# The values' product one pair of tiles later in each beat of a recurrent attention kernel

## The chip, the cores and the metric

The kernel runs on one core of a Trainium2 chip. The metric is the device time of one launch in microseconds (us), as the median of several runs. TensorE (PE) multiplies matrices, VectorE (DVE) and ScalarE (ACT) read the products from PSUM, GpSimd (POOL) does slow elementwise work, and SyncE's queue (SP) starts the DMAs. Each engine works through its own list of instructions in order and waits on semaphores.

## The reference

Sixteen sequences of 512 rows by 128 features are normalised. Each goes through attention over itself with 16 heads of size 8 ("own"), then its output attends over two past states of 256 rows each ("past"), and a gate mixes both. A feed-forward block of width 384 gives a factor, and the product is added to the input.

```python
xn = layernorm(x)
q, k, v = (split_heads(xn @ W + b) for W, b in ((Wq, bq), (Wk, bk), (Wv, bv)))
output = merge_heads(softmax(q @ k.T * SCALE) @ v) @ Wo + bo
rq = split_heads(output @ Wrq + brq)
rk, rv = (split_heads(past_states @ W + b) for W, b in ((Wrk, brk), (Wrv, brv)))
recursive = merge_heads(softmax(rq @ rk.T * SCALE) @ rv).mean(over the two past states)
gate = sigmoid(concat(output, recursive) @ Wg + bg)
s = output * (1 - gate) + recursive * gate
h = silu(xn @ w_gate.T) * (xn @ w_up.T)
return x + s * silu(h @ w_down.T)
```

## The kernel before

The work is cut into stages: the own attention and the past attention of each of the 16 sequences, 32 stages in all. A stage has 64 tiles of 128 x 512 scores, taken four to a beat, so it has 16 beats. A softmax needs the maximum of each row before the exponential, and the kernel gets it by computing the scores twice, in two orientations: once for the maxima (bank MX, `maxima_tile`, line 784) and, one stage later, once for the exponentials (bank SC, `score_tile`, line 806). In a slot of 16 beats the maxima of one stage and the scores of the stage before it are interleaved tile by tile. Odd slots score an own stage and even slots a past stage, so two slots, a pair, repeat with 32 beats. Here the beats are numbered 0 to 15 within a slot, and "odd 7" is beat 7 of an odd slot.

On TensorE `run` writes the order of a beat. Four pairs of tiles, MX0 and SC0 to MX3 and SC3, stand in it; a pair works on the two halves of the array's rows side by side. After the second pair stands the values' product of the preceding beat, `weigh_values` at line 823: four products of the probabilities with the values, accumulated over 8 beats (own) or 4 beats (past) into one PSUM bank, CT. At the end of the beat stands a small product, one of the projections, of the feed-forward block's or of the transposes (bank Z; `small_task`, lines 678 to 764), which the slot's table names for that beat.

What TensorE waits for is written into the same functions. MX and SC are rings of three banks: the maxima tile n waits until VectorE has reduced tile n - 3, and the score tile n until ScalarE has made the exponential of tile n - 3. In two places of a stage, tiles 57 and 59, the ring takes the second oldest bank (`SECOND_OLDEST`), so tile 57 waits for tile 55. The maxima run four beats behind the scores (`LAG`), so tile 57 of the maxima stands in beat 2 of a slot and tile 57 of the scores in beat 14; each is the second tile of its beat. The values' product waits for the fourth exponential of the preceding beat (`exp_done`), since it reads its four tiles of probabilities.

VectorE takes four reductions a beat, R0 to R3 (line 974, each 128 x 512). The small product of the preceding beat, where it is one of the feed-forward block (lines 1013, 1017, 1022), comes after R0 or after R1, and three times in a pair a reciprocal of the softmax's sums (line 1027) follows R3. ScalarE takes, in this order, the exponentials E0 and E1 (line 869), the eviction of CT into U where the preceding beat closed a group (line 880: `take_contexts`, twice in an own stage and four times in a past one, 96 in all), E2 and E3, and its part of the beat's small product. The eviction waits for the last of the group's products (`beats_done`).

Evictions stand in beats 0 and 8 of odd slots and in beats 0, 4, 8 and 12 of even ones. In the last slot there are maxima in the first four beats only, and the values' product stands there behind the fourth pair from then on.

Of the kernel before, what the change touches and what calls it, by code (L numbers as in the profile page):

```python
# [67 lines left out]
def stage(kind, n):  # L68

    if kind == "own":  # L70
        return n if n in (0, 1, 2) else 2 * n - 2 if n == BATCH - 1 else 2 * n - 1
    return 2 * n + 3 if n in (0, BATCH - 3) else 2 * n + 1 if n == BATCH - 1 else 2 * n + 2
# [239 lines left out]
def build(nc, x, xT, past, weights, columns, rows, w_gate, w_up, w_down, out):  # L312
    with ExitStack() as ctx:
# [147 lines left out]
        def order(task):  # L461

            name, _, n = task.rpartition(" ")
            return (name, int(n)) if n.isdigit() else (task, 0)
# [12 lines left out]
        def part_before(name, i, beat):  # L477

            k = beat.index((name, i))
            return beat[k - 1] if k and order(beat[k - 1][0])[0] == order(name)[0] and beat[k - 1][1] == i else None  # L480
# [183 lines left out]
        def _(pe):  # L664
# [6 lines left out]
            def keep_busy(n):  # L671

                for _ in range(n):
                    nc.tensor.matmul(CT[:, 0:128], ident[:], ident[:], start=True, stop=True)
# [93 lines left out]
            def maxima_tile(kind, i, s, beat, j):  # L768

                group, st = divmod(beat, ST)  # L770
                u = MAXIMA_ORDER[j]
                n, pos, rows = QUAD * beat + j, 2 * group + u // 2, slice(STACK * (u % 2), STACK * (u % 2) + STACK)
                qs, ks = (stack_q[i % 2], stack_k[i % 2]) if kind == "own" else (stack_rq[rq_buffer(i)], stack_rk)
                if n % (QUAD * ST) == 0:
                    for name in ("q", "k") if kind == "own" else ("rq",):
                        pe.wait_ge(stacked[name][group], 32 * (i + 1))
                    if kind == "past" and i == 0:
                        pe.wait_ge(past_stacked[group], 32)
                wide = maxima_bank(s, n)
                if wide is not None and n >= 2 * RING:  # L780
                    pe.wait_ge(max_taken, n - 2 * RING + 1)
                elif wide is None and in_ring(s, n) > 0:
                    pe.wait_ge(max_taken, in_ring(s, n))
                nc.tensor.matmul((MX[BANK[n]] if wide is None else (MX + SC)[wide])[:], qs[rows, pos, st * 128:(st + 1) * 128],  # L784
                                 ks[rows, pos, :], start=True, stop=True).then_inc(max_scored, 1)

            def score_tile(kind, i, s, beat, j):

                group, st = divmod(beat, ST)
                u = SCORES_ORDER[j]  # L790
                n, pos, rows = QUAD * beat + j, 2 * group + u // 2, slice(STACK * (u % 2), STACK * (u % 2) + STACK)
                qs, ks = (stack_q[i % 2], stack_k[i % 2]) if kind == "own" else (stack_rq[rq_buffer(i)], stack_rk)
                if n == 0:
                    pe.wait_ge(top_loaded[kind], MW[kind] * (32 * i + 16))
                if n == TILES // 2:
                    pe.wait_ge(top_loaded[kind], MW[kind] * (32 * i + 32))
                wide = score_bank(s, n)
                if s == 0 and n < RING:
                    pe.wait_ge(max_taken, TILES - FREED - RING + n + 1)
                if wide is not None and RING <= n - FREED < 2 * RING:  # L800
                    pe.wait_ge(max_taken, TILES * (s + 1))
                elif wide is not None and n - FREED >= 2 * RING:
                    pe.wait_ge(exp_done, TILES * s + (n - 2 * RING + 1))
                elif in_ring(s, n) > 0:
                    pe.wait_ge(exp_done, in_ring(s, n))
                nc.tensor.matmul((SC[BANK[n]] if wide is None else all_banks[wide])[:], ks[rows, pos, st * 128:(st + 1) * 128],  # L806
                                 qs[rows, pos, :], start=True, stop=True).then_inc(scored, 1)

            def weigh_values(kind, i, s, beat, U_before):

                group, st = divmod(beat, ST)
                vals = values[i % 2] if kind == "own" else past_values
                per = ST * GROUPS // UROUNDS[kind]
                pe.wait_ge(exp_done, (TILES * s + 4 * (beat + 1)))
                if beat == 0 and kind == "own":
                    pe.wait_ge(emptied["v"], 2 * i + 2)
                if beat == 0 and kind == "past" and i == 0:
                    pe.wait_ge(emptied["past v"], 1)
                if beat % per == 0 and U_before:
                    k0, v0 = U_before  # L820
                    pe.wait_ge(U_filled[k0], v0)
                for u in range(QUAD):
                    last = nc.tensor.matmul(CT[32 * u:32 * u + 32, :], vals[:, st, (FIRST_HEAD if kind == "own" else PAST_HEAD)[group] + u, :],  # L823
                                            probs[:, beat % PBUF, u, :], start=(beat % per == 0),
                                            stop=(beat % per == per - 1), skip_group_check=True)
                last.then_inc(beats_done, 1)

            def run(slots, before, pending, U_before):
                for k, slot in enumerate(slots):
                    E = slot.probs  # L830
                    for b in range(BEATS):
                        M = slot.maxima_of(b)
                        for j in range(QUAD):
                            if M:
                                maxima_tile(*M[0], stage(*M[0]), M[1], j)
                            if E:
                                score_tile(*E, stage(*E), b, j)
                            if j == (1 if M else 3) and pending:
                                kind, i, beat = pending
                                weigh_values(kind, i, stage(kind, i), beat, U_before)  # L840
                                per = BEATS // UROUNDS[kind]
                                if beat % per == per - 1:
                                    U_before = (kind, UROUNDS[kind] * i + (beat // per + 1))
                        for name, i in slot.small.get(b, ()):

                            small_task(name, i, None if before and before == part_before(name, i, slot.small[b]) else before)
                            before = (name, i)
                        if k < 2 and b in slot.small:
                            keep_busy(FILL if M else AFTER.get(order(slot.small[b][0][0])[0], 0))
                        elif k < 2 and M:  # L850
                            keep_busy(FILL)
                        pending = (*E, b) if E else None
# [3 lines left out]
            AFTER = {"xnT": 2, "q": 2, "k": 2, "v": 4, "past T": 2, "past k": 8}  # L856
            FILL = 5
            run(all_slots(), None, None, None)


# [396 lines left out]
```

## Time and profile before

| | us |
|---|---|
| median of 3 runs | 1534.99 (1534.24 to 1536.07) |
| the profiled execution | 1534.09 |
| its span, first to last instruction | 1532.3 |
| PE busy | 1464.3 (96%) |
| VectorE busy | 1377.2 (90%) |
| ScalarE busy | 1258.0 (82%) |
| GpSimd busy | 621.1 (41%) |

PE's busy time counts a matmul from its start to its modelled end, with those that overlap counted once, so two tiles side by side and a single one look alike. The start times of the instructions in the timeline are the better measure: what a beat takes is the distance from one values' product to the next.

### The profile page before, as it was taken

What the parts mean: (1) busy time and instruction counts of PE and PEld (TensorE: products, weight loads), DVE (VectorE), ACT (ScalarE), POOL (GpSimd) and SP (SyncE); (2) the same over time, 40 slices, a digit from 0 to 9 for tenths busy, and PEclk for the clock granted to TensorE, in tenths of its full rate; (3) what the DMA queues carried; (4) which work ended last, traced back from release to release, by engine and by line L of the source; (5) the groups of instructions that cost most, each with busy time, mean ns of one, the idle gap of its engine ahead of it and who ended that gap; (6) DMA issues with size and microseconds to landing.
All of it is one profiled execution on the core that took longest, in us unless ns stands there. A gap on an engine that the chain in (4) does not pass through costs nothing.

```text
span 1532.3 us, 28192 instructions
## 1 busy us (share of the span) xinstructions
PE 1464.3 (96%) x9680; PEld 435.1 (28%) x9680; DVE 1377.2 (90%) x2368; ACT 1258.0 (82%) x2585; POOL 621.1 (41%) x896
## 2 busy tenths in 40 slices
PE   7998999999999999999999999999999999999886
PEld 6522222222222222222222222222222222322222
DVE  6897999999999999999899999989999999999982
ACT  3386888888888888888888888888888889888886
POOL 4523424354433444453354443345443365302222
PEclk9999999999999999999999999999999999999998
DMA  6312533242433334243332524334243344213320
GB/s 139 74 37 65 105 91 87 68 95 73 104 86 95 87 89 99 68 108 89 87 80 82 112 72 98 91 88 86 76 102 85 95 89 116 63 39 81 90 73 31
DMA packets 128588, 130.09 MB, mean 85 GB/s; under 512 B 37056, under 2 KB 96576, under 8 KB 128448
## 3 DMA queue, kind: packets, MB, share of 16 engines
q1 hardware_dynamic: 128448, 128.31, 34.6%
q8 instruction: 78, 1.28, 0.3%
q14 instruction: 62, 0.51, 0.1%
HBM read 39.72 MB, written 34.01 MB: 48 GB/s over the span
## 4 chain that ended last, share of the span: by engine, by line
PE 72%; DVE 21%; ACT 3%; issue 2%; POOL 1%; SPq 1%; DMA 1%; ACTq 0%; POOLq 0%; DVEq 0%
PE CT L823 28%; PE MX L784 26%; DVE top_past L974 10%; DVE top_own L974 8%; PE Z L764 3%; PE Z L759 2%; ACT probs L869 2%; PE Z L761 1%; PE Z L750 1%; PE Z L756 1%; PE Z L752 1%; PE Z L736 1%; PE Z L739 1%; DVE hT L1017 1%; PE SC L806 1%
## 5 line engine op out<-in xcount | busy, mean ns | idle before, releaser
L869 ACT ACTIVATE probs<-SC 128x512 f32<-128x512 f32 x2024 | 1099.6, 605 | 179.2 <-PE SC L806 175.2
L974 DVE TENSOR_REDUCE top_own<-MX 128x1 f32<-128x512 f32 x1000 | 625.6, 682 | 66.8 <-PE MX L784 64.6
L974 DVE TENSOR_REDUCE top_past<-MX 128x2 f32<-128x512 f32 x1024 | 639.2, 683 | 38.4 <-PE MX L784 32.9
L784 PE MATMUL MX<-stack_k,stack_q 64*128 64x512 bf16 x1000 | 310.5, 383 | 19.1 <-DVE top_own L974 14.5
L806 PE MATMUL SC<-stack_q,stack_k 64*128 64x512 bf16 x1024 | 319.0, 382 | 0.3
L784 PE MATMUL MX<-stack_rk,stack_rq 64*128 64x512 bf16 x960 | 295.6, 382 | 9.6 <-DVE top_past L974 8.3
L806 PE MATMUL SC<-stack_rq,stack_rk 64*128 64x512 bf16 x960 | 300.0, 382 | 0.2
L823 PE MATMUL CT<-probs,past_values 128*32 128x512 f32 x2048 | 272.8, 605 | 7.6 <-ACT probs L869 4.8
L823 PE MATMUL CT<-probs,values 128*32 128x512 f32 x2048 | 273.6, 606 | 1.0
L1123 POOL CAST top_parts_own<-top_own 128x32 bf16<-128x32 f32 x32 | 6.7, 209 | 355.0 <-DVE top_own L974 354.9
L784 PEld LDWEIGHTS MX<-stack_k,stack_q 64*128 64x128 bf16 x1000 | 61.1, 94 | 309.4 <-DVE top_own L974 279.2
L784 PEld LDWEIGHTS MX<-stack_rk,stack_rq 64*128 64x128 bf16 x960 | 59.3, 93 | 298.3 <-DVE top_past L974 255.6
L1123 POOL CAST top_parts_past<-top_past 128x64 bf16<-128x64 f32 x32 | 7.6, 236 | 266.2 <-DVE top_past L974 266.2
L932 ACT ACTIVATE tanh_f<-Z 128x256 f32<-128x256 f32 x128 | 49.4, 389 | 42.7 <-PE Z L759 21.4
L761 PE MATMUL Z<-xnT,wffn 128*128 128x256 f32 x192 | 65.3, 424 | 4.0 <-DVE tanh_f L1013 2.2
L823 PEld LDWEIGHTS CT<-probs,past_values 128*32 128x32 f32 x2048 | 40.3, 108 | 100.2 <-ACT probs L869 80.7
L823 PEld LDWEIGHTS CT<-probs,values 128*32 128x32 f32 x2048 | 40.3, 108 | 99.0 <-ACT probs L869 78.6
L759 PE MATMUL Z<-xnT,wffn 128*128 128x256 f32 x192 | 65.6, 426 | 2.5 <-DVE hT L1017 0.6
L880 ACT ACTIVATE U<-CT 128x512 f32<-128x512 f32 x96 | 57.3, 597 | 12.5 <-PE CT L823 5.2
L806 PEld LDWEIGHTS SC<-stack_q,stack_k 64*128 64x128 bf16 x1024 | 64.6, 93 | 5.7 <-ACT probs L869 5.0
L806 PEld LDWEIGHTS SC<-stack_rq,stack_rk 64*128 64x128 bf16 x960 | 61.4, 93 | 5.5 <-ACT probs L869 4.7
L513 POOL TENSOR_TENSOR inv_past<-tanh_g,inv_past 128x512 f32<-128x512 f32 x15 | 19.1, 1273 | 100.4 <-ACT tanh_g L929 100.4
(148 smaller groups left out, 1426.2 us busy)
## 6 DMA issues: line engine op xcount, KB each, us to landing
u_d<-U SPq DMA_DIRECT2D x92, 256.0 KB, 3.2
stack_q<-parts_q SPq DMA_DIRECT2D x128, 128.0 KB, 3.2
stack_k<-parts_k SPq DMA_DIRECT2D x128, 128.0 KB, 3.3
stack_rq<-parts_rq SPq DMA_DIRECT2D x120, 128.0 KB, 3.3
ctx_past<-u_d SPq DMA_DIRECT2D x60, 128.0 KB
inv_past<-inv_d SPq DMA_DIRECT2D x60, 128.0 KB
x_in<-x SPq DMA_DIRECT2D x16, 256.0 KB, 3.9
g_d<-g_new SPq DMA_DIRECT2D x16, 256.0 KB, 3.7
```

The costliest lines, as they stand in the source:

```text
L513: ops.tensor_tensor(diff, tanh_g[:], diff, ALU.mult).then_inc(gated_steps, 1)
L736: last = nc.tensor.matmul(Zc, Wk, xnT[i % 2][:, columns], start=True, stop=True)
L759: last = nc.tensor.matmul(Zc, wffn[:, 0, n // 2 * 128:(n // 2 + 1) * 128], xnT[i % 2][:, columns], start=True, stop=True)
L761: last = nc.tensor.matmul(Zc, wffn[:, 1, n // 2 * 128:(n // 2 + 1) * 128], xnT[i % 2][:, columns], start=True, stop=True)
L764: last = nc.tensor.matmul(Zc, wffn[:, 2, b * 128:(b + 1) * 128], hT[:, b, columns], start=(b == 0), stop=(b == NB - 1))
L784: nc.tensor.matmul((MX[BANK[n]] if wide is None else (MX + SC)[wide])[:], qs[rows, pos, st * 128:(st + 1) * 128], ks[rows, pos, :], start= ...
L806: nc.tensor.matmul((SC[BANK[n]] if wide is None else all_banks[wide])[:], ks[rows, pos, st * 128:(st + 1) * 128], qs[rows, pos, :], start= ...
L823: last = nc.tensor.matmul(CT[32 * u:32 * u + 32, :], vals[:, st, (FIRST_HEAD if kind == "own" else PAST_HEAD)[group] + u, :], probs[:, bea ...
L869: nc.scalar.activation(probs[:, beat % PBUF, u, :], (SC[BANK[n]] if wide is None else all_banks[wide])[:], ACT.Exp, scale=SCALE).then_inc( ...
L880: nc.scalar.activation(U[:, n % 2, :], CT[:], ACT.Copy).then_inc(U_filled[kind], 1)
L932: nc.scalar.activation(tanh_f[:, columns], Zc, ACT.Tanh, scale=2.0 if kind == "ffn y" else 0.5).then_inc(tanh_done[kind], 1)
L974: nc.vector.tensor_reduce(top[kind][:, half, :, u % 2, c, st], (MX[BANK[n]] if maxima_bank(s, n) is None else (MX + SC)[maxima_bank(s, n)] ...
```

## The change

In beats that have maxima, the values' product of the preceding beat is issued after the third pair of tiles in place of the second. The condition around the small products moves them into the loop over the pairs at its last turn, which is the place where they stood. No instruction and no wait is added or removed, and the other engines' lists are untouched.

```diff
                             if E:
                                 score_tile(*E, stage(*E), b, j)
-                            if j == (1 if M else 3) and pending:
+                            if j == (2 if M else 3) and pending:
                                 kind, i, beat = pending
                                 weigh_values(kind, i, stage(kind, i), beat, U_before)
                                 per = BEATS // UROUNDS[kind]
                                 if beat % per == per - 1:
                                     U_before = (kind, UROUNDS[kind] * i + (beat // per + 1))
-                        for name, i in slot.small.get(b, ()):
-
-                            small_task(name, i, None if before and before == part_before(name, i, slot.small[b]) else before)
-                            before = (name, i)
+                            if j == 3:
+                                for name, i in slot.small.get(b, ()):
+
+                                    small_task(name, i, None if before and before == part_before(name, i, slot.small[b]) else before)
+                                    before = (name, i)
```

## Rows read from the trace of the kernel before

**Rows 1.** Busy time by engine in one pair: us, PE, PEld, DVE, ACT, POOL, clock, DMA.

```profile
526.42:617.35 90.93, 89.13 (x593) 24.98 (x591) 84.67 (x147) 77.98 (x162) 40.04 (x58) 1.00 0.37 89
```

**Rows 2.** Timeline of TensorE, an odd slot's beats 2 and 3: start, length, instruction, idle time.

```profile
578.23 1.06 PE L823 MATMUL CT<-probs,values 128*32 128x512 f32 x8
579.23 0.39 PE L784 MATMUL MX<-stack_k,stack_q 64*128 64x512 bf16 x1
...
579.46 0.38 PE L784 MATMUL MX<-stack_k,stack_q 64*128 64x512 bf16 x1
...
579.76 0.70 PE L734 MATMUL Z<-xnT,W 128*128 128x256 f32 x2
580.40 0.39 PE L784 MATMUL MX<-stack_k,stack_q 64*128 64x512 bf16 x1
...
580.62 0.38 PE L784 MATMUL MX<-stack_k,stack_q 64*128 64x512 bf16 x1
...
580.93 0.63 PE L823 MATMUL CT<-probs,values 128*32 128x512 f32 x3
```

**Rows 3.** Timeline of TensorE, even beat 15 into odd beat 0 (no small product).

```profile
569.79 1.06 PE L823 MATMUL CT<-probs,past_values 128*32 128x512 f32 x8
...
571.01 0.38 PE L784 MATMUL MX<-stack_k,stack_q 64*128 64x512 bf16 x1
...
571.23 0.38 PE L784 MATMUL MX<-stack_k,stack_q 64*128 64x512 bf16 x1
...
572.38 1.06 PE L823 MATMUL CT<-probs,past_values 128*32 128x512 f32 x8
```

**Rows 4.** Timeline of TensorE, an even slot's beats 12 to 14.

```profile
561.40 1.06 PE L823 MATMUL CT<-probs,past_values 128*32 128x512 f32 x8
...
564.16 1.06 PE L823 MATMUL CT<-probs,past_values 128*32 128x512 f32 x8
...
565.17 0.39 PE L806 MATMUL SC<-stack_rq,stack_rk 64*128 64x512 bf16 x1
...
566.76 0.39 PE L806 MATMUL SC<-stack_rq,stack_rk 64*128 64x512 bf16 x1
567.08 1.07 PE L823 MATMUL CT<-probs,past_values 128*32 128x512 f32 x8
```

**Rows 5.** Timeline of ScalarE, the same beats.

```profile
562.54 0.60 ACT L880 ACTIVATE U<-CT 128x512 f32<-128x512 f32 x1
563.03 1.08 ACT L869 ACTIVATE probs<-SC 128x512 f32<-128x512 f32 x2
...
565.62 1.08 ACT L869 ACTIVATE probs<-SC 128x512 f32<-128x512 f32 x2 [0.36 <-PE SC L806]
```

**Rows 6.** Timeline of TensorE, an odd slot's beats 1 and 2.

```profile
575.14 1.06 PE L823 MATMUL CT<-probs,values 128*32 128x512 f32 x8
576.14 0.39 PE L784 MATMUL MX<-stack_k,stack_q 64*128 64x512 bf16 x1
...
577.91 0.39 PE L784 MATMUL MX<-stack_k,stack_q 64*128 64x512 bf16 x1 [0.21 <-DVE top_own L974]
```

**Rows 7.** Timeline of VectorE: the same beats, and an even slot's beat 0.

```profile
576.57 2.48 DVE L974 TENSOR_REDUCE top_own<-MX 128x1 f32<-128x512 f32 x4 [0.28 <-PE MX L784]
...
526.95 0.41 DVE L1017 TENSOR_TENSOR hT<-tanh_f,Z 128x256 f32<-128x256 f32 x1
527.28 2.48 DVE L974 TENSOR_REDUCE top_past<-MX 128x2 f32<-128x512 f32 x4
```

**Rows 8.** Timeline of TensorE: values' products of odd beats 7, 8, 11 and 12.

```profile
591.62 1.06 PE L823 MATMUL CT<-probs,values 128*32 128x512 f32 x8
...
594.44 1.06 PE L823 MATMUL CT<-probs,values 128*32 128x512 f32 x8
...
602.63 1.06 PE L823 MATMUL CT<-probs,values 128*32 128x512 f32 x8
...
605.90 1.06 PE L823 MATMUL CT<-probs,values 128*32 128x512 f32 x8
```

## The prediction

> **What bounds the kernel now.** I read the busy times by stretch first. The slots repeat in pairs, and one pair takes 90.93 us: TensorE is busy for 98% of it, VectorE for 93%, ScalarE for 86%, at a granted TensorE clock of 1.00 [rows 1]. None of these shows waiting on TensorE, whose busy time can't tell two tiles side by side from one. So I went to its timeline and took the distances between starts. The beat at 578.23 waits for nothing: from the values' product (CT) 1.00 us to MX2, 0.23 to MX3, 0.30 to the small product (Z), 0.64 to MX0, 0.22 to MX1, 0.31 to the next CT, in sum 2.70 [rows 2]. Others are longer than their own work: 2.59 for even beat 15, which has no Z and whose work is 1.00 + 3 x 0.22 + 0.31, about 1.98 [rows 3]; 2.76 for even beat 12, whose Z is a short transpose [rows 4]. The kernel is bound by TensorE in order, plus what it waits in some beats for VectorE (rings of three banks) and for ScalarE. The question is which of these waits the new order takes away and which it adds.
>
> **The sum of TensorE's work stays.** The new order of a beat is MX0, MX1, MX2, CT, MX3, Z. Its distances are the same six: 0.22 + 0.22 + 0.31 + 1.00 + 0.30 + 0.64 = 2.70 [rows 2]. The one new neighbourhood is MX2 straight behind SC1, where the two tiles change halves of the array. The same change of halves stands today where MX0 follows SC3 without a Z: 0.22 [rows 3]. So the cost is nothing. The small products keep their place, and no DMA or other queue is passed: only CT and the third pair change places.
>
> **What the waits become.** CT needs the fourth exponential E3 of the beat before; so does SC2, whose bank comes free with it. Today CT asks first, after SC1. After the change SC2 asks, 0.31 earlier in the beat than CT, and MX2 asks for VectorE's R3 instead of coming 1.00 behind CT. I go through a pair by kinds of beats, each from its CT to the next.
>
> A, six beats with an eviction, a loss. In even beat 12 CT starts at 561.40, the eviction of CT's bank at 562.54, E2 at 563.03, and the next CT at 564.16, right behind E3 [rows 4, 5]. So a closed loop through ScalarE, 1.14 + 0.49 + 1.13 = 2.76 us, sets this beat now. CT to E3 stays as long, since ScalarE takes the eviction ahead of E2 and E3 whatever TensorE does. But what waits for E3 is now SC2, and CT comes 0.31 behind SC2. The loop becomes 2.76 + 0.31 = 3.07. All six beats (2.76 to 2.82 now, 16.65 in sum) go to 3.07. Even beat 4 also follows a reciprocal on VectorE and has a feed-forward step; I put it 0.11 higher, at 3.18, an estimate by the way of D with R0 later by most of a reduction. Sum 18.53: **+1.88 us a pair**. What hides the wait today is the values' product itself: it stands before SC2, and E3 is done just when the next one is due.
>
> B, beat 1 of either slot, a gain. MX1 of beat 2 is tile 57, which takes the second oldest bank and so waits for R3 of beat 1. MX2 starts at 576.14, R2 0.43 later, R3 a further 0.60 (four reductions take 2.48, the last 0.68), and MX1 0.74 behind R3's start, at 577.91 [rows 6, 7]; without a wait it were due 0.37 sooner, and the beat takes 3.09 against 2.70. After the change MX2 lies 1.31 ahead of MX3, so R2 is done by the time and R3 needs only its own tile: MX3 + 0.43 + 0.74 = 1.17, and MX1 is due at 0.30 + 0.64 + 0.22 = 1.16. The wait is gone but for 0.02. Two beats, 3.09 to 2.72: **-0.73**.
>
> C, beat 13 of either slot. SC1 of beat 14 waits in the same way for E3. In the even slot SC2 starts at 565.17, E2 at 565.62, SC1 at 566.76, and the beat takes 2.92 [rows 4, 5]. E3 is then free to start 0.45 behind SC3, and an exponential's start lies 0.65 ahead of the tile that it frees: SC3 + 1.10, against 1.18 when SC1 is due. The even one falls to 2.71: -0.20. In the odd one VectorE is late in any case (next paragraph).
>
> D and E, beats beside feed-forward steps. A reduction comes every 0.60 and a feed-forward step adds 0.33 (526.95 to 527.28) [rows 7]. From MX0 of a beat VectorE needs 0.45 to start R0, 1.80 to R3, 0.33 for the step, 0.74 to free MX2's bank in the next beat: 3.32. TensorE needs 3.14 for the same way where Z is 0.64. So a beat with a step loses up to 0.17, unless TensorE waited for VectorE in the beat before: then R0 comes 0.60 behind R3, which is 0.74 - 0.60 = 0.14 ahead of MX2, and that much comes back. By hand through the pair: odd 7, odd 10 and even 7 take 2.87, even 2 2.84, even 3 2.73; now they take 2.70 to 2.82 (odd 7 is 2.82 [rows 8], two are the plain 2.70): **+0.33**. In odd 11 the gate's Z waits today for VectorE's step, since R1 comes late (3.27 [rows 8]); after the change R1 is done 0.3 sooner in the beat's order: -0.14.
>
> F, four short beats (odd 5 and 13, even 5 and 15; now 2.59 to 2.91, the one at 569.79 is 2.59 [rows 3]). Z is 0.3 us or less there, and VectorE sets the pace. By the way of D they take 0.45 + 1.80 + 0.74 less the way to MX2: 2.53 for those without a step, 2.73 and 2.87 for those with one: -0.15 in sum.
>
> Sum: 1.88 - 0.73 - 0.20 + 0.33 - 0.14 - 0.15 = +0.99 us a pair. Of the 32 slots with scores 31 have maxima throughout, 15.5 pairs: **+15.3 us**. The first and last slots have other tables, but evictions in the same places, so I take them as the rest. The profiled execution was 1534.09, so 1549.4; the median is 0.9 higher. I predict 1550.
>
> Bounds. Where nothing is gained in B to F and E costs twice what I took, a pair loses 1.88 + 0.67 = 2.55, or 39 us. Where every wait of TensorE outside the evictions goes, it gains: they are 0.78 in B, 0.2 in C, 0.14 in D, 0.33 in E and some 2.0 in F (an estimate: 1.98 of work in the one without Z [rows 3], 0.2 to 0.3 more in those with a transpose), 3.4 in all, against 1.88 lost: -1.5 a pair, or -24 us.
>
> VectorE is the busiest of the engines that read PSUM, and its idle 6.3 us a pair [rows 1] are waits for MX. The Trainium skill (Perfetto Trace Analysis, Identifying the Most-Contended Engine and Optimization Strategy) says to take the engine with the highest occupancy, not to go by TensorE's matmul busy share, and to close that engine's gaps by letting their dependencies start sooner. By that rule this change is right: it brings VectorE's third tile 1.00 us sooner, and the rival below that goes faster is what it would do. The timeline speaks against it, since the loop of A passes only through ScalarE and TensorE.
>
> **The rivals.**
> - Faster: VectorE's queue stays full. With a third tile in hand before CT, VectorE passes the short beats and the steps without leaving TensorE to wait, and the waits of TensorE for it, 3.4 a pair, go. It decides where more than 1.88 of these goes. For it: VectorE's idle time lies before MX2's arrival (0.28 at 576.57 [rows 7]). Against it: a short beat's work on TensorE is under the 2.40 of four reductions, so some wait must stay. At full price 1511. Chance 0.10.
> - The same: gains and the loss cancel. The loss of A has a fixed price, so B to F would have to bring twice my 0.89. About 1535 to 1538. Chance 0.08.
> - Slower by more: B to F bring nothing, because VectorE or ScalarE, held up by the eviction beats, is still late in the beats after. 1.88 to 2.55 a pair: 1564 to 1574. Chance 0.14.
> - It does not do what it says: hardly possible here, as the order of TensorE's list is fixed by the program; beats without maxima (the last twelve with scores) stay as they are, and are left out of the 15.5 pairs.
>
> **How the numbers follow.** The forecast, 1538 to 1564 around 1550, has 0.68: the price of A is a closed loop that the trace shows, while each of B to F may be off by its own size. The range leaves out half of the faster rival and part of the slowest: 1536 to 1566. About 0.2% (3 us) is what a measurement can tell from no change here. Slower by more than that: 0.68 + 0.14 = 0.82; the same 0.08; faster 0.10.
>
> **What would show it.** Right: the CTs around an eviction 3.07 apart in all six beats; odd and even beat 1 at 2.70 to 2.75; ScalarE idle 0.3 us or more before each eviction, waiting for CT; TensorE's Z beats without waits still 2.70; a pair of 91.9. Wrong: eviction beats below 2.9 (then E3 does not hold SC2, or the eviction starts sooner after CT than 1.14), CT to MX3 or MX1 to MX2 longer than 1.00 and 0.22 (then the order itself costs), a pair below 90.9 (then VectorE's queue was worth more than I gave it), or a granted clock below 1.00 between 150 and 1480 us.

## The result and the profile after

The changed kernel takes 1550.47 us (median of 4 runs, 1548.96 to 1552.15) against 1534.62 for the kernel before in the same runs: a ratio of 1.010, with a 95% interval of 1.0085 to 1.0116. It is slower, by 15.9 us. The forecast was 1550, within 1538 to 1564. The rows below are from a profiled execution of 1551.88 us.

The busy times of one pair of slots come first (columns: us, then busy us of PE, PEld, DVE, ACT, POOL, clock, share of DMA, GB/s).

```profile
533.57:625.55 91.98, 90.95 (x593) 27.64 (x591) 85.07 (x146) 79.78 (x162) 40.12 (x57) 1.00 0.37 88
```

Against [rows 1] the pair grew from 90.93 to 91.98 us, at the same granted clock of 1.00. The forecast was 91.9. VectorE's idle time in it went from 6.3 to 6.9 us.

Now the eviction of even beat 12 on TensorE, as in [rows 4]. The values' product (CT, line 823) at 569.32 closes a group.

```profile
569.32 1.06 PE L823 MATMUL CT<-probs,past_values 128*32 128x512 f32 x8
570.32 0.39 PE L784 MATMUL MX<-stack_k,stack_q 64*128 64x512 bf16 x1
...
571.34 0.39 PE L784 MATMUL MX<-stack_k,stack_q 64*128 64x512 bf16 x1
571.60 0.39 PE L806 MATMUL SC<-stack_rq,stack_rk 64*128 64x512 bf16 x1
571.93 0.39 PE L784 MATMUL MX<-stack_k,stack_q 64*128 64x512 bf16 x1
572.08 0.39 PE L806 MATMUL SC<-stack_rq,stack_rk 64*128 64x512 bf16 x1
572.40 1.06 PE L823 MATMUL CT<-probs,past_values 128*32 128x512 f32 x8
```

And ScalarE in the same stretch, as in [rows 5]; behind the arrow stands what ended its idle time.

```profile
569.03 1.09 ACT L870 ACTIVATE probs<-SC 128x512 f32<-128x512 f32 x2
570.45 0.60 ACT L881 ACTIVATE U<-CT 128x512 f32<-128x512 f32 x1 [0.34 <-PE CT L823]
570.95 1.08 ACT L870 ACTIVATE probs<-SC 128x512 f32<-128x512 f32 x2
```

ScalarE has done E0 and E1 and stands idle for 0.34 us until CT's bank is full. The eviction starts 1.13 behind CT, E2 0.50 later, and SC2 goes at 572.08, straight behind E3, which ends at 572.03. From CT to SC2 these are 2.76 us, which is the loop that set the beat before. But the next CT is now 0.32 behind SC2: 572.40, a beat of 3.08. One sees SC1 (571.60) and SC2 (572.08) each trail the MX tile of their pair: both wait for ScalarE. Over the whole run ScalarE waits 41.3 us for CT before its 96 evictions, against 5.2 in the kernel before (the last number of each line; the first line is before, the second after):

```profile
L880 ACT ACTIVATE U<-CT 128x512 f32<-128x512 f32 x96 | 57.3, 597 | 12.5 <-PE CT L823 5.2
L881 ACT ACTIVATE U<-CT 128x512 f32<-128x512 f32 x96 | 57.3, 597 | 41.4 <-PE CT L823 41.3
```

The gain shows in odd beats 1 and 2, as in [rows 6, 2]:

```profile
583.44 1.07 PE L823 MATMUL CT<-probs,values 128*32 128x512 f32 x8
584.44 0.39 PE L784 MATMUL MX<-stack_k,stack_q 64*128 64x512 bf16 x1
...
584.76 0.70 PE L734 MATMUL Z<-xnT,W 128*128 128x256 f32 x2
585.39 0.39 PE L784 MATMUL MX<-stack_k,stack_q 64*128 64x512 bf16 x1
...
585.61 0.38 PE L784 MATMUL MX<-stack_k,stack_q 64*128 64x512 bf16 x1
...
585.84 0.38 PE L784 MATMUL MX<-stack_k,stack_q 64*128 64x512 bf16 x1
586.14 1.06 PE L823 MATMUL CT<-probs,values 128*32 128x512 f32 x8
```

CT to CT is 2.71 (2.70 by the rounded starts) in place of 3.09. MX1 of beat 2, tile 57 (585.61), no longer waits, and the distances between the pieces are those of before: CT to MX3 1.00, MX3 to Z 0.32, Z to MX0 0.63, pair to pair 0.22, the last pair to CT 0.30.

### The profile page after: what moved, and what is told of

The parts are those of the page before. It is cut to its first block, busy times and chain, and to the rows that moved or that the text cites. A ratio compares the mean times of both kernels' runs of the same rounds, so it can differ in the third digit from the quotient of the medians.

```text
span 1550.1 us, 28192 instructions
## 1 busy us (share of the span) xinstructions
PE 1493.3 (96%) x9680; PEld 475.2 (31%) x9680; DVE 1384.2 (89%) x2368; ACT 1284.0 (83%) x2585; POOL 622.4 (40%) x896
## 4 chain that ended last, share of the span: by engine, by line
PE 74%; DVE 21%; issue 2%; ACT 1%; POOL 1%; DMA 1%; SPq 0%; ACTq 0%; POOLq 0%; DVEq 0%
PE CT L823 25%; PE MX L784 24%; DVE top_past L975 10%; DVE top_own L975 7%; PE SC L806 5%; PE Z L764 3%; PE Z L759 3%; PE Z L761 3%; PE Z L750 1%; PE Z L756 1%; PE Z L752 1%; PE Z L734 1%; PE Z L736 1%; PE Z L739 1%; ACT probs L870 1%
## 5 line engine op out<-in xcount | busy, mean ns | idle before, releaser
L784 PE MATMUL MX<-stack_k,stack_q 64*128 64x512 bf16 x1000 | 321.5, 385 | 18.2 <-DVE top_own L975 11.5
L806 PE MATMUL SC<-stack_q,stack_k 64*128 64x512 bf16 x1024 | 333.8, 384 | 0.0
L806 PE MATMUL SC<-stack_rq,stack_rk 64*128 64x512 bf16 x960 | 312.0, 383 | 1.7 <-ACT probs L870 1.6
L784 PE MATMUL MX<-stack_rk,stack_rq 64*128 64x512 bf16 x960 | 305.3, 382 | 7.5 <-DVE top_past L975 5.1
L784 PEld LDWEIGHTS MX<-stack_k,stack_q 64*128 64x128 bf16 x1000 | 77.2, 93 | 336.0 <-DVE top_own L975 269.6
L784 PEld LDWEIGHTS MX<-stack_rk,stack_rq 64*128 64x128 bf16 x960 | 73.2, 93 | 330.2 <-DVE top_past L975 285.3
L881 ACT ACTIVATE U<-CT 128x512 f32<-128x512 f32 x96 | 57.3, 597 | 41.4 <-PE CT L823 41.3
L806 PEld LDWEIGHTS SC<-stack_q,stack_k 64*128 64x128 bf16 x1024 | 81.2, 93 | 26.1 <-ACT probs L870 16.7
L806 PEld LDWEIGHTS SC<-stack_rq,stack_rk 64*128 64x128 bf16 x960 | 76.7, 93 | 29.4 <-ACT probs L870 20.8
```

Of the source, the lines that this page charges most:

```text
L881: nc.scalar.activation(U[:, n % 2, :], CT[:], ACT.Copy).then_inc(U_filled[kind], 1)
```

## The experiments

Theory 1 is the prediction's: the loss is the closed loop through ScalarE's eviction, and the beats without an eviction gain. Theory 2, its rival for the loss: MX2 now waits for VectorE's R3 ahead of the values' product, whatever ScalarE does. In that case the order of ScalarE's list would not matter.

**The eviction behind E3, in the changed kernel (e1_evict_last).**

```diff
                             for j in (0, 1):
                                 probabilities(*E, stage(*E), b, j)
+                        if E:
+                            for j in (2, 3):
+                                probabilities(*E, stage(*E), b, j)
                         if pending:
                             kind, i, beat = pending
 ...
                             if beat % per == per - 1:
                                 take_contexts(kind, i, stage(kind, i), beat)
-                        if E:
-                            for j in (2, 3):
-                                probabilities(*E, stage(*E), b, j)
```

> The changed kernel, with one edit on ScalarE: the eviction of CT stands behind all four exponentials of its beat instead of between the second and the third. Theory 1 (the loss is the closed loop CT, eviction, E2, E3, SC2, CT): E3 no longer passes through the eviction, the loop falls from 3.07 to 1.00 + 0.45 + 0.65 + 0.31 = 2.41 and binds no more; the six beats fall from 18.5 to about 16.8 by TensorE's own work and VectorE's steps, some 1.5 us a pair: 1524 to 1530, faster than both kernels. Theory 2 (the loss is MX2 waiting for VectorE's R3 ahead of the values' product, whatever ScalarE does): 1548 to 1552, as the changed kernel.

Measured: 1527.34 us, ratio to the kernel before 0.995 (0.9937 to 0.997). Moving one ScalarE instruction by two places takes 23 us off the changed kernel, more than the change had cost. Even beat 12 on ScalarE:

```profile
560.92 1.58 ACT L870 ACTIVATE probs<-SC 128x512 f32<-128x512 f32 x3
562.67 0.60 ACT L870 ACTIVATE probs<-SC 128x512 f32<-128x512 f32 x1 [0.17 <-PE SC L806]
563.16 0.59 ACT L881 ACTIVATE U<-CT 128x512 f32<-128x512 f32 x1
563.64 0.28 ACT L907 ACTIVATE topT_own<-Z 128x128 bf16<-128x128 bf16 x1
```

Nothing stands between E1 and E2 any more, and the eviction finds its bank full. On TensorE the two values' products around it, with the third pair's MX2 between them:

```profile
561.21 1.07 PE L823 MATMUL CT<-probs,past_values 128*32 128x512 f32 x8
...
563.83 0.39 PE L784 MATMUL MX<-stack_k,stack_q 64*128 64x512 bf16 x1 [0.21 <-DVE top_own L975]
563.83 0.39 PE L806 MATMUL SC<-stack_rq,stack_rk 64*128 64x512 bf16 x1
564.15 1.04 PE L823 MATMUL CT<-probs,past_values 128*32 128x512 f32 x5
```

The beat fell from 3.08 to 2.94, and what ends last in it is now VectorE: this is a short beat with a feed-forward step. So theory 2's wait exists, but it stands second, behind the loop. Five of the six beats were set by the loop and fell to 2.69 to 2.94; even beat 4 stayed at 3.12, where the reciprocal and the step on VectorE come together. The six take 17.09 in sum, against 18.51 in the changed kernel and 16.65 before, so 1.42 of the loss of 1.86 is gone. Three beats became longer than in the changed kernel, though: even beat 3 and odd beat 9 by 0.08 and 0.09, and even beat 1 takes 2.94 in place of 2.73. VectorE in even beats 0 and 1 (525.91 to 531.71):

```profile
526.19 0.41 DVE L1018 TENSOR_TENSOR hT<-tanh_f,Z 128x256 f32<-128x256 f32 x1
526.52 2.48 DVE L975 TENSOR_REDUCE top_past<-MX 128x2 f32<-128x512 f32 x4
528.91 0.41 DVE L1018 TENSOR_TENSOR hT<-tanh_f,Z 128x256 f32<-128x256 f32 x1
529.24 3.19 DVE L975 TENSOR_REDUCE top_past<-MX 128x2 f32<-128x512 f32 x5
```

It works without a pause, with a step in each beat, and the two beats take 5.80 together in both kernels. In the changed kernel VectorE caught up while TensorE waited for the eviction in beat 0. In this pair of beats the loop's wait therefore costs nothing of its own.

**The same edit in the kernel before (e2_before_evict_last).**

> The kernel before, with the same edit on ScalarE. Theory 1: there SC2 stands behind CT, so E3 starts only 1.94 after CT, the eviction 2.43 after it and ends at 3.03; the next group's first product waits for it, a loop of about 3.09 in place of 2.76. Six beats a pair, +0.33 each or a little less: 1558 to 1566, slower than before by about as much as the change itself. So the same edit would help behind the third pair and hurt behind the second. Theory 2: the eviction is off the path in either order, 1533 to 1537.

Measured: 1567.15 us, ratio 1.022 (1.0201 to 1.0231): 32.5 us slower, just above the forecast's 1566, where the same edit made the changed kernel 23 us faster. Even beat 0 on TensorE:

```profile
536.60 1.06 PE L823 MATMUL CT<-probs,values 128*32 128x512 f32 x8
...
539.77 1.06 PE L823 MATMUL CT<-probs,past_values 128*32 128x512 f32 x8 [0.40 <-ACT U L880]
```

and on ScalarE:

```profile
538.05 1.08 ACT L869 ACTIVATE probs<-SC 128x512 f32<-128x512 f32 x2 [0.45 <-PE SC L806]
539.03 0.60 ACT L880 ACTIVATE U<-CT 128x512 f32<-128x512 f32 x1
```

Behind the second pair the fourth exponential is late in the beat (SC2 stands behind CT), so an eviction after it ends at 539.63, and CT's bank is handed over too late. The beat takes 3.17, a little above the 3.09 of the forecast. The two places belong together: an eviction between E1 and E2 suits a product behind the second pair, one behind E3 suits a product behind the third. Theory 2 can't give the two signs.

**Only the closing products behind the second pair (e3_closing_second).**

```diff
-                            if j == (2 if M else 3) and pending:
+                            closes = pending and pending[2] % (BEATS // UROUNDS[pending[0]]) == BEATS // UROUNDS[pending[0]] - 1
+                            if j == ((1 if closes else 2) if M else 3) and pending:
```

> The changed kernel, but a values' product that closes a group (the one that an eviction waits for, six in a pair) stands behind the second pair as before; all others stand behind the third. Theory 1: CT of such a beat starts 0.22 sooner after the CT ahead of it, and the loop to the next, which is still behind a third pair, stays at 3.07: 0.22 less for each of six, -1.3 us a pair, 1527 to 1533. Theory 2: 26 of 32 beats keep the new order, so most of the loss stays: 1545 to 1550.

Measured: 1532.11 us, ratio 0.998 (0.9972 to 0.9991), 18 us under the changed kernel with 26 of 32 beats still in the new order. Three values' products around even beat 8:

```profile
547.81 1.07 PE L823 MATMUL CT<-probs,past_values 128*32 128x512 f32 x8
550.38 1.06 PE L823 MATMUL CT<-probs,past_values 128*32 128x512 f32 x8
553.47 1.06 PE L823 MATMUL CT<-probs,past_values 128*32 128x512 f32 x8
```

The closing product comes 2.57 behind the one before it, and the next one 3.09 behind it: the loop is as long as in the changed kernel, but it begins sooner. That is theory 1 again. The pair fell by 1.21 us, for 1.3 forecast, though not by 0.22 in each of the six places. Four of the six beats are the loop at 3.09; even beat 12 takes 3.15. Even beats 3 and 4 take 5.98 together against 5.91, so nothing is gained there: the third pair ahead of the next product waits for VectorE, which takes a reciprocal and two steps in these beats.

**The gains by another way: the ring's turn moved, in the kernel before (e4_before_ring).**

```diff
-SECOND_OLDEST = (57, 59)
+SECOND_OLDEST = (58, 60)
```

> The kernel before with the ring's out-of-turn banks moved from tiles 57 and 59 to 58 and 60. It tests the gains B and C, in the old order: if beat 1 is 3.09 because tile 57 (the second of its beat) asks for tile 55, then tile 58 (the third) asks for tile 56 long done, and tile 60 (the first of the next beat) for tile 58, which is just done. B falls from 3.09 to about 2.70 twice a pair, C by 0.2 each: -0.8 to -1.2 us a pair, 1516 to 1523. If beat 1 is long for another reason (VectorE's backlog after the short beat and the transpose), it stays: 1533 to 1537, or slower.

Measured: 1517.28 us, ratio 0.989 (0.9875 to 0.9904), faster than both kernels. Odd beats 1 and 2 on TensorE:

```profile
568.94 1.06 PE L823 MATMUL CT<-probs,values 128*32 128x512 f32 x8
569.94 0.39 PE L784 MATMUL MX<-stack_k,stack_q 64*128 64x512 bf16 x1
...
571.33 0.38 PE L784 MATMUL MX<-stack_k,stack_q 64*128 64x512 bf16 x1
...
571.64 1.06 PE L823 MATMUL CT<-probs,values 128*32 128x512 f32 x8
```

CT to CT is 2.70, without the values' product having moved: MX1 (571.33) no longer asks for the reduction of the tile issued last but one. Even beat 13, whose gain is C, falls from 2.91 to 2.71. So gains B and C are the ring's two turns, and VectorE's backlog is not what made these beats long.

**The ring's turn moved in the changed kernel (e5_after_ring).** The edit is the one of e4_before_ring.

> The changed kernel with the ring's out-of-turn banks at tiles 58 and 60, the edit that brought the kernel before down by 17 us. Theory 1 (a tile pays for its turn by how long ago TensorE issued the tile whose bank it takes): behind the third pair it must cost. Tile 58 is now the tile straight ahead of the values' product and asks for tile 56, issued only 0.44 us sooner: 0.44 + x = 0.45 + 0.74 gives x = 0.75 in beat 2 for VectorE, and 0.45 + 0.65 - 0.44 = 0.66 in beat 14 for ScalarE, in both slots of a pair. Less what B and C still wait, 2.5 to 2.8 us a pair: 1588 to 1595. Theory 2 (the ring's places are good or bad whatever the order of a beat): as in the kernel before, faster by up to 17 us or the same, 1533 to 1552.

Measured: 1581.47 us, ratio 1.030 (1.0281 to 1.0322): 31 us above the changed kernel, with the constant that took 17 off the kernel before. Odd beat 2:

```profile
594.42 0.38 PE L784 MATMUL MX<-stack_k,stack_q 64*128 64x512 bf16 x1
...
595.37 0.39 PE L784 MATMUL MX<-stack_k,stack_q 64*128 64x512 bf16 x1 [0.57 <-DVE top_own L975]
...
595.69 1.07 PE L823 MATMUL CT<-probs,values 128*32 128x512 f32 x8
```

MX2 comes 0.95 behind MX1 where 0.22 is the pace: a wait of 0.73, for 0.75 forecast. The sum was forecast too high (1588 to 1595). The pair grew by 2.37 where 2.5 to 2.8 was forecast: in odd beat 13 VectorE already holds MX2 up, so the ring's wait there adds 0.32 and not 0.66. And 15.5 such pairs would make 37 us, where the time grew by 31, so the slots with other tables grew by less.

**The ring and the feed-forward steps, in the kernel before (e6_ring_steps_early).**

```diff
-SECOND_OLDEST = (57, 59)
+SECOND_OLDEST = (58, 60)
 ...
-                        after = (2 if any(order(name)[0] in ("ffn gate", "ffn y") for name, _ in late) else 1)
+                        after = 1
```

> The kernel before with the ring's out-of-turn banks at tiles 58 and 60, and on VectorE every feed-forward step behind the beat's first reduction (before: behind the second where it is a gate's or y's). It tests step D: in odd 11 and in the beats beside the gate's steps TensorE's small product is said to wait for a step that comes one reduction late. Theory 1: MX3 to Z falls from 0.43 to 0.48 back to 0.31 in those seven beats, odd 11 falls from 3.27 to 3.13, others from 2.82 or 2.79 to 2.70 to 2.75, some 0.4 to 0.6 us a pair against the kernel with the ring alone (1517): 1507 to 1512. Theory 2 (these beats go at VectorE's own pace of four reductions and a step, wherever the step stands): 1515 to 1519.

Measured: 1509.47 us, ratio 0.984 (0.982 to 0.9852), 8 us under the ring alone, as forecast, and the fastest of all. The pair is 0.43 shorter than with the ring alone, though even beat 4 became 0.10 longer. Odd beat 11, which took 3.27 [rows 8]:

```profile
592.63 1.06 PE L823 MATMUL CT<-probs,values 128*32 128x512 f32 x8
...
593.85 0.38 PE L784 MATMUL MX<-stack_rk,stack_rq 64*128 64x512 bf16 x1
...
594.16 0.70 PE L756 MATMUL Z<-oT,W 128*128 128x256 f32 x2
...
595.76 1.07 PE L823 MATMUL CT<-probs,values 128*32 128x512 f32 x8
```

Z follows MX3 by 0.31, and the beat takes 3.13: in the kernel before it followed by 0.47 and waited there for the feed-forward gate's step on VectorE, as step D had it.

## Why the prediction was right, point by point

**TensorE's work stays.** Shown: the beat at 583.44 is 2.71 with the same pieces, and MX2 behind SC1 comes at 0.23 though the halves change.

**A, the evictions.** Forecast 3.07 for five beats and 3.18 for even beat 4; measured 3.08 and 3.12. The loss is 1.86 us a pair for 1.88. ScalarE stood idle for 0.34 to 0.64 before the six evictions of the pair, where 0.3 or more was the sign. That the loop is the cause is shown by e1 (it opens, and 1.42 of the 1.86 goes), by e2 (the same edit closes another loop in the old order) and by e3.

**B and C.** Forecast 2.72 for beat 1 of either slot; measured 2.71 in the odd and 2.73 in the even one. C fell to 2.71, as forecast. e4 shows the mechanism, the ring's turn. One thing the prediction did not see: in the even slot the gain needs the eviction's wait ahead of it. Without that wait (e1) beat 1 takes 2.94, and beats 0 and 1 take 5.80 together, as with it. Before the change they took 5.85, so there A and B nearly cancel.

**D and E.** Odd beat 11 fell to 3.13, as forecast; e6 shows why it had been longer. Of E's five beats four are as forecast within 0.01 (2.87 three times, 2.84). Even beat 3 takes 2.79 for 2.73: Z comes 0.36 behind MX3 in place of 0.31, and MX2 0.28 behind MX1 in place of 0.22, both behind VectorE. The prediction let more come back after a beat that had waited itself. Its own five beats add up to +0.36 and not the +0.33 that it wrote; measured are +0.41.

**F.** Forecast 2.53 twice, 2.73 and 2.87; measured 2.53, 2.54, 2.72 and 2.87. In sum that is -0.16, for -0.15. The terms given for 2.53 (0.45 + 1.80 + 0.74 less 0.44) make 2.55.

**The sum.** +0.99 us a pair was forecast, and the pair grew by 1.05. The forecast of 15.5 equal pairs gave 15.3 us; the medians lie 15.9 apart. That the median came within 0.5 us of the forecast is luck: the four runs span 3.2 us, and the two profiled executions lie 17.8 apart. Only two slots in three follow the regular table. By the starts of the values' products in the two profiles, 25 slots in the middle grew by 13.7 us, where 12.5 equal pairs make 13.1; the rest of the kernel grew by 4.1.

**The rivals.** The faster one would have needed VectorE's gaps to close. They did not: 6.3 us a pair became 6.9. For the same time, or for a much slower one, B to F would have had to bring as much as A costs, or nothing; they brought 0.81 of the 0.89 forecast. The advice of the Trainium skill to bring the busiest engine's operands sooner (Perfetto Trace Analysis, Identifying the Most-Contended Engine and Optimization Strategy) did work in single beats here, B above all (3.09 to 2.71), though VectorE's gaps in that odd beat did not close (0.28 us before, 0.28 and 0.26 after). But the loop through ScalarE, busy for 86% of the pair in the kernel before, sets six beats, and their loss is more than twice what the other beats gain.

## What to carry to other kernels

Before moving a step within an in-order list, write down the closed loops that pass through it (here CT, eviction, E2, E3, SC2, CT) and ask which of their pieces the move puts inside: where the loop sets the pace, a piece moved between its wait and its next turn is added in full, each time round. Two engines' orders belong together, so test the place in the one list with the matching place in the other; the same edit was worth -23 us in one order and +32 in the other. Where one beat in a repeated pattern is longer than its twin with the same work, look for what is special in its indices: moving the ring's two out-of-turn banks brought more (17 us) than the whole change cost.

## What the runs showed of the hardware that was not expected

A values' product that waits for an eviction starts later behind it than one that waits for an exponential. In e2 the eviction ends at 539.63 and CT starts at 539.77, 0.14 later (0.14 or 0.15 for all 68 evictions between 250 and 1300 us); in the kernel before E3 ends at 564.11 and CT starts at 564.16, 0.05 later [rows 4, 5]. That is about the 0.08 by which e2's loop was longer than forecast. Why the two differ was not tried: by the program the product behind an eviction has two waits ahead of it, for the exponential and for the eviction, and the other has one.
